# Score blocks regrouped, with one kept in mirrored place; a narrower low part of x; another normaliser at the end

### What is the reference?

```python
e_struct = jnp.einsum('bid,bjd,rd->bijr', hidden, hidden, a_rel)
e_time = jnp.einsum('bijt,rt->bijr', jnp.cos(A_interval[..., None] * time_w), t_rel)
e = jax.nn.leaky_relu(e_struct + e_time, negative_slope=0.2)
sel = jnp.take_along_axis(e, jnp.clip(adj - 1, 0, 4)[..., None], axis=-1)[..., 0]
alpha = jax.nn.softmax(jnp.where((adj >= 1) & (adj <= 5), sel, NEG), axis=-1)
out = _layernorm(hidden + jnp.einsum('bij,bjd->bid', alpha, hidden))
```

### What does the change do?

The 36 blocks are grouped anew: still 12 groups, but blocks (0, 0) and (7, 0) form one, the second multiplied as row 0 by column 7, that is, as its mirror. A fourth number in `SETS` is the distance between the columns of a group. Since block (7, 0) is now held turned, tile 0 masks seven blocks directly and takes the eighth through TensorE, and tile 7 masks two directly, whose mask comes in two DMA transposes, and takes six through TensorE. The transposes of a batch stay 28. `x_lo` loses its two constant columns, so the 8 of 24 attention products that read it are 256 wide. At the end GpSimd computes the inverse root with one power, VectorE applies the norm to all eight tiles as (y + shift) * rstd, and ScalarE applies nothing any more.

```diff
 SETS = [
-    [(1, 0, 2), (0, 0, 1)],
-    [(2, 0, 3)],
-    [(3, 0, 4)],
-    [(4, 0, 3)],
-    [(4, 3, 2), (5, 0, 3)],
-    [(5, 3, 3), (6, 0, 4)],
-    [(6, 4, 3), (7, 0, 4)],
-    [(7, 4, 4)],
+    [(1, 0, 2, 1)],
+    [(2, 0, 3, 1)],
+    [(3, 0, 4, 1)],
+    [(4, 0, 3, 1), (4, 3, 2, 1)],
+    [(5, 0, 3, 1), (5, 3, 3, 1)],
+    [(6, 0, 4, 1), (0, 0, 2, 7)],
+    [(6, 4, 3, 1), (7, 1, 4, 1)],
+    [(7, 5, 3, 1)],
 ]
+STORED = [slice(0, 7), *[slice(c, 8) for c in range(1, 7)], slice(0, 8, 7)]
+TURNED_ROWS = [range(7, 8), *[range(0, c) for c in range(1, 7)], range(1, 7)]
...
-        x_lo = sb("x_lo", [P, 2, TILES, DS], F32R)
+        x_lo = sb("x_lo", [P, 2, TILES, D], F32R)
...
         def block_at(half, row, column):
+            row, column = max(row, column), min(row, column)
             return even_blocks[:, column, row, :] if half == 0 else odd_blocks[:, row, column, :]
...
-                sp.dma_start_transpose(maskT[:, k % MASK_SLOTS, c:TILES, :], bits[:, k % BITS_SLOTS, c * P:N]).then_inc(mask_turned[k % MASK_SLOTS], 16)
+                parts = [slice(0, 1), slice(TILES - 1, TILES)] if c == TILES - 1 else [STORED[c]]
+                for part in parts:
+                    sp.dma_start_transpose(maskT[:, k % MASK_SLOTS, part, :],
+                                           bits[:, k % BITS_SLOTS, part.start * P:part.stop * P]).then_inc(mask_turned[k % MASK_SLOTS], 16)
...
+            def normaliser_of_last(part):
+                first, last = LAST_PARTS[part]
+                pool.wait_ge(y_ready, ALL - TILES + last)
+                pool.tensor_scalar(shift[:, 1, first:last], row_sums[:, TILES + first:TILES + last], -1.0 / D, None, ALU.mult).then_inc(last_mean_ready, 1)
+                pool.wait_ge(squared_ready, ALL - TILES + last)
+                pool.tensor_scalar(squared[:, 1, first:last], squared[:, 1, first:last], 1.0 / D ** 3, EPS, ALU.mult, ALU.add).then_inc(last_var_ready, 1)
+                pool.wait_ge(last_var_ready, part + 1)
+                pool.tensor_tensor(rstd[:, 1, first:last], squared[:, 1, first:last], minus_half[:, first:last], ALU.pow).then_inc(last_norm_ready, 1)
...
-            def normaliser_of_last(part):
-                first, last = LAST_PARTS[part]
-                sums, var = row_sums[:, TILES + first:TILES + last], squared[:, 1, first:last]
-                result = rstd[:, 1, first:last]
-                dve.wait_ge(squared_ready, ALL - TILES + last)
-                for k in range(NEWTON_OPS):
-                    newton_rsqrt(dve, k, result, var, newton_last[:, first:last]).then_inc(last_step, 1)
-                    dve.wait_ge(last_step, part * NEWTON_OPS + (k + 1))
-                dve.scalar_tensor_tensor(out=shift[:, 1, first:last], in0=sums, scalar=-1.0 / D, in1=result,
-                                         op0=ALU.mult, op1=ALU.mult).then_inc(last_norm_ready, 1)
+            def apply_last(part):
+                first, last = LAST_PARTS[part]
+                dve.wait_ge(last_mean_ready, part + 1)
+                dve.wait_ge(last_norm_ready, part + 1)
+                for c in range(first, last):
+                    dve.tensor_scalar(y[:, 1, c, :], y[:, 1, c, :], shift[:, 1, c:c + 1], rstd[:, 1, c:c + 1], ALU.add, ALU.mult).then_inc(last_applied, 1)
...
-                if c == 0:
-                    return
...
-                for a in range(c):
+                for a in TURNED_ROWS[c]:
...
-                    width = max(count, 2) * P
-                    target = ps_scores[:, score_bank(n), 0:width]
-                    columns = slice(column * P, column * P + width)
+                    target = ps_scores[:, score_bank(n), 0:count * P]
...
-                            last = pe.matmul(target, left[:, row, d, :], right[:, half, d, columns],
+                            columns = right[:, half, d, :].rearrange("p (c i) -> p c i", i=P)[:, column:column + (count - 1) * apart + 1:apart, :]
+                            last = pe.matmul(target.rearrange("p (c i) -> p c i", i=P), left[:, row, d, :], columns,
...
-                        last = pe.matmul(ps_o[:, q % 2, 0:DS], left[:, q % 2, a, :], right[:, half, a, :],
+                        width = right.shape[-1]
+                        last = pe.matmul(ps_o[:, q % 2, 0:width], left[:, q % 2, a, :], right[:, half, a, :],
```

More of the change, by code:

```diff
@@ L85, with masks_turned, masks_since, masks_in_pair @@
 MASK_SLOTS = 2
+def masks_turned(k):
+    return sum(2 if m % len(SETS) == len(SETS) - 1 else 1 for m in range(k % MASK_SLOTS, k + 1, MASK_SLOTS))
+def masks_since(j):
+    return sum(2 if m % len(SETS) == len(SETS) - 1 else 1 for m in range(j, j - BITS_SLOTS, -MASK_SLOTS))
+def masks_in_pair(slot):
+    return masks_turned(PAIR - MASK_SLOTS + slot)
 APPLIED = [(), (), (), (), (), (0, 1, 2), (3, 4, 5), (6, 7)]
 LAST_PARTS = [(0, 6), (6, 8)]
-POOL_APPLIES = [(4, 5), (6,)]
-ACT_APPLIES = [(0, 1, 2, 3), (7,)]
 PAIR = 16
@@ L161, in relation_attention @@
         out_of_bounds = sb("out_of_bounds", [P, 2 * TILES + 1])
-        newton_last = sb("newton_last", [P, TILES])
         suspect = sb("suspect", [P, 2])
@@ L176, in relation_attention, with blocks_of_row @@
         odd_blocks = leaky[:, TILES:TILES * (TILES + 1), :].rearrange("p (a c) i -> p a c i", a=TILES)
-        def blocks_of_row(half, row, column, count):
+        def blocks_of_row(half, row, column, count, apart):
+            if apart > 1:
+                return even_blocks[:, 0, 0:TILES:apart, :] if half == 0 else odd_blocks[:, 0:TILES:apart, 0, :]
             if half == 0:
@@ L183, in blocks_of_column @@
         def blocks_of_column(half, column):
+            if column == TILES - 1:
+                return even_blocks[:, 0:TILES:TILES - 1, TILES - 1, :] if half == 0 else odd_blocks[:, TILES - 1, 0:TILES:TILES - 1, :]
             if half == 0:
-                return even_blocks[:, column, column:TILES, :]
-            return odd_blocks[:, column:TILES, column, :]
+                return even_blocks[:, column, STORED[column], :]
+            return odd_blocks[:, STORED[column], column, :]
         def block_at(half, row, column):
+            row, column = max(row, column), min(row, column)
             return even_blocks[:, column, row, :] if half == 0 else odd_blocks[:, row, column, :]
@@ L244, in relation_attention @@
         check_step = sem("check_step")
-        last_step = sem("last_step")
+        last_mean_ready = sem("last_mean_ready")
+        last_var_ready = sem("last_var_ready")
         norm_step = sem("norm_step")
@@ L249, in relation_attention @@
         applied = sem("applied")
-        applied_by_act = sem("applied_by_act")
+        last_applied = sem("last_applied")
         suspect_step = sem("suspect_step")
@@ L400, in _ @@
             for k, (first, last) in enumerate(LAST_PARTS):
-                sp.wait_ge(applied, ALL - TILES + sum(len(tiles) for tiles in POOL_APPLIES[:k + 1]))
-                sp.wait_ge(applied_by_act, sum(len(tiles) for tiles in ACT_APPLIES[:k + 1]))
+                sp.wait_ge(last_applied, last)
                 sp.dma_start(out_blocks[:, ALL - TILES + first:ALL - TILES + last, :], y[:, 1, first:last, :]).then_inc(out_stored[1], 16)
@@ L421, in convert @@
                 until_all(pool, loop, (adj_loaded[j % ADJ_SLOTS], 16 * (j // ADJ_SLOTS + 1), 16 * PAIR // ADJ_SLOTS),
-                          (mask_turned[(j - BITS_SLOTS) % MASK_SLOTS], 16 * ((j - BITS_SLOTS) // MASK_SLOTS + 1), 16 * PAIR // MASK_SLOTS),
-                          (sT_ready, (j - BITS_SLOTS) // TILES * (TILES - 1) + (j - BITS_SLOTS) % TILES, 2 * (TILES - 1)))
+                          (mask_turned[j % MASK_SLOTS], 16 * (masks_turned(j) - masks_since(j)), 16 * masks_in_pair(j % MASK_SLOTS)),
+                          (sT_ready, j - BITS_SLOTS + 1, PAIR))
                 pool.tensor_scalar(bits[:, j % BITS_SLOTS, :], adj_rows[:, j % ADJ_SLOTS, :], -1.0, MASKED, ALU.add, ALU.mult).then_inc(bits_ready, 1)
@@ L431, in split_x, with apply_norm @@
                 until(pool, x_hi_ready, g + 1, loop, PAIR)
-                pool.tensor_tensor(x_lo[:, half, c, 0:D], x_rows[:, g % PAIR, :], x_hi[:, half, c, 0:D].bitcast(F32),
+                pool.tensor_tensor(x_lo[:, half, c, :], x_rows[:, g % PAIR, :], x_hi[:, half, c, 0:D].bitcast(F32),
                                    ALU.subtract).then_inc(x_lo_ready, 1)
-            def apply_norm(g, loop, part=0):
+            def apply_norm(g, loop):
                 half, c = g // TILES % 2, g % TILES
[L437 to L440, removed]
+                until_all(pool, loop, (norm_ready, g // TILES + 1, 2))
                 pool.tensor_scalar(y[:, half, c, :], y[:, half, c, :], rstd[:, half, c:c + 1], shift[:, half, c:c + 1],
@@ L486, in _ @@
             steps(pool, step, -PREP, ALL)
[L487 to L492, removed]
+            for part in range(len(LAST_PARTS)):
+                normaliser_of_last(part)
             check_batch(B - 1, None)
@@ L514, in raise_xT @@
```

(43 more changed lines are left out.)

### Where does the old version spend its time?

How to read it: one execution, slowest core, us unless ns; L and a number is a source line. 1 busy time by engine, 2 the same in 40 slices (tenths; PEclk the granted TensorE clock), 3 DMA queues, 4 the chain that set the end, 5 groups by cost and what they waited for, 6 DMA issues and landing times.

```text
span 717.4 us, 18443 instructions
## 1 busy us (share of the span) xinstructions
PE 694.1 (97%) x5416; PEld 665.7 (93%) x5416; DVE 561.7 (78%) x1297; ACT 528.8 (74%) x1018; POOL 566.9 (79%) x702
## 2 busy tenths in 40 slices
PE   7799999999999999999999999999999999999795
PEld 6699999999999999999999999999999999999694
DVE  4697888778697887878778797887878788786664
ACT  5677787777777776877778778777868778776664
POOL 2656579697896979879797997979979697987971
PEclk9999999999999999999999999999999999999998
DMA  4985557669575685956668585686857659485622
GB/s 132 273 264 173 177 170 194 200 194 236 171 211 195 167 254 157 246 176 179 214 179 231 175 228 182 172 237 169 258 158 197 213 156 263 142 225 142 166 59 89
DMA packets 149729, 136.77 MB, mean 191 GB/s; under 512 B 84160, under 2 KB 133312, under 8 KB 149696
## 3 DMA queue, kind: packets, MB, share of 16 engines
q1 hardware_dynamic: 147968, 136.35, 66.2%
q10 hardware_dynamic: 1728, 0.01, 0.1%
HBM read 100.67 MB, written 16.78 MB: 164 GB/s over the span
## 4 chain that ended last, share of the span: by engine, by line
PE 91%; POOL 3%; DMA 2%; DVE 1%; issue 1%; ACT 0%; ACTq 0%; SPq 0%; POOLq 0%; DVEq 0%
PE ps_o L867 50%; PE ps_scores L845 27%; PE ps_sT L830 7%; PE ps_x L855 4%; PE ps_sT L831 3%; POOL y L441 1%; POOL bits L424 1%; DMA maskT<-bits 1%; DMA x_rows<-in_x_dram 1%; DMA a_cols<-in_L_gnn_a_rel_dram 0%; DVE ax_lo L666 0%; DVE xT_lo L663 0%; POOL x_hi L430 0%; POOL x_lo L432 0%; PE ps_o L875 0%
## 5 line engine op out<-in xcount | busy, mean ns | idle before, releaser
L867 PE MATMUL ps_o<-x_hi,pT_hi 128*128 128x258 f32 x1024 | 299.3, 292 | 5.1 <-POOL x_lo L432 5.1
L867 PE MATMUL ps_o<-x_hi,pT_lo 128*128 128x258 f32 x1024 | 290.5, 284 | 0.0
L867 PE MATMUL ps_o<-x_lo,pT_hi 128*128 128x258 f32 x1024 | 289.5, 283 | 0.0
L545 ACT ACTIVATE leaky<-ps_scores,steep_c 128x256 f32<-128x256 f32 (+2 forms) x192 | 111.7, 584 | 157.8 <-PE ps_scores L845 156.6
L424 POOL TENSOR_SCALAR bits<-adj_rows 128x1024 bf16<-128x1024 int32 x128 | 141.7, 1107 | 91.5 <-PE ps_sT L831 65.1
L867 PEld LDWEIGHTS ps_o<-x_hi,pT_hi 128*128 128x128 f32 x1024 | 194.5, 190 | 6.7 <-POOL x_lo L432 5.4
L867 PEld LDWEIGHTS ps_o<-x_lo,pT_hi 128*128 128x128 f32 x1024 | 195.0, 190 | 0.6
L867 PEld LDWEIGHTS ps_o<-x_hi,pT_lo 128*128 128x128 f32 x1024 | 194.1, 190 | 0.0
L657 DVE TENSOR_TENSOR pT_lo<-probs,pT_hi 128x1024 fp32r<-128x1024 f32 x128 | 174.8, 1366 | 18.2 <-ACT pT_hi L510 10.1
L510 ACT ACTIVATE pT_hi<-probs 128x1024 fp32r<-128x1024 f32 x128 | 134.6, 1052 | 11.2 <-PE ps_o L867 11.2
L845 PE MATMUL ps_scores<-xT_hi,ax_hi 128*128 128x384 f32 (+2 forms) x384 | 132.1, 344 | 7.4 <-DVE ax_lo L666 6.8
(11 more groups left out here) (84 smaller groups left out, 938.4 us busy)
## 6 DMA issues: line engine op xcount, KB each, us to landing
adj_rows<-in_adj_dram SPq DMA_DIRECT2D x128, 512.0 KB, 4.4
x_prep<-in_x_dram SPq DMA_DIRECT2D x64, 256.0 KB, 2.9
x_rows<-in_x_dram SPq DMA_DIRECT2D x64, 256.0 KB, 3.0
out_dram<-y SPq DMA_DIRECT2D x30, 512.0 KB, 3.3
maskT<-bits SPq DMA_TRANSPOSE x128, 3.1
out_dram<-y SPq DMA_DIRECT2D x1, 768.0 KB, 3.7
out_dram<-y SPq DMA_DIRECT2D x1, 256.0 KB, 3.4
a_cols<-in_L_gnn_a_rel_dram ACTq DMA_DIRECT2D x2, 2.5 KB, 2.9
```

The source lines that it names most:

```text
L545: act.activation(blocks_of_row(half, row, column, count), ps_scores[:, score_bank(n), 0:count * P].rearrange("p (c i) -> p c i", i=P), ACT ...
L867: last = pe.matmul(ps_o[:, q % 2, 0:DS], left[:, q % 2, a, :], right[:, half, a, :], start=(a == 0 and m == 0), stop=(a == TILES - 1 and m ...
```

### How long did it take before?

| | |
|---|---|
| median of 3 runs | 722.49 us (721.73 to 722.66) |
| the profiled execution | 719.49 us, its span 717.4 us |
| PE busy | 694.1 us, 97% |
| GpSimd (POOL) busy | 566.9 us, 79% |
| VectorE (DVE) busy | 561.7 us, 78% |
| ScalarE (ACT) busy | 528.8 us, 74% |
| PE share of the chain that ended last | 91% |

### Did it help?

New time over old: 0.9958, so close to no change.

The changed kernel takes 717.62 us (median of 8 runs, 716.72 to 718.41); the kernel before takes 720.51 us beside it (8 runs, 719.35 to 722.66; its first three were the high ones). The ratio is 0.9958, with a 95% interval of 0.9944 to 0.9973: 2.9 us faster, where 7.5 us were forecast. The 715.0 us of the forecast were counted down from the 722.49 us of the first three runs; counted from the 720.51 us beside the changed kernel, they would be 5.5 us. The profiled execution took 717.59 us with a span of 715.7 us, against 719.49 and 717.4 us.

The account below looks back on a forecast made before the run. TensorE was taken to bound the kernel. Savings of 5.6 (regrouping), 0.9 (narrower low part of x) and 1.3 us (new end) sum to 7.8; less 0.3 for opening waits, the forecast was 715.0 us, between 713.0 and 718.5.

Parts of the forecast that it names:

- the two small parts: Low part of x narrowed by two columns, 0.9 us, and the new end of the kernel, 1.3 us.
- The regrouping, to which 5.6 us were given: Score products: one padded block fewer a batch turns a 512 into a 384 in 96 products, 0.058 us each.
- TensorE's cost goes by columns, 0.45 ns each: TensorE products: starts 0.17 us apart for 384 columns, 0.23 for 512, 0.12 for 256, about 0.45 ns a column.
- the narrowed products: Attention products reading the low part of x: two columns cut from 1024 products, 0.9 ns each, 0.9 us.
- A saved column comes off the end, with 0.3 us given back at the start: Whole run: TensorE's savings shorten it, less 0.3 us for opening waits where regrouped sets meet fresh rows of x.
- TensorE at a granted clock of 1.00: Middle of the run: TensorE never idle, at granted clock 1.00, with VectorE, ScalarE and GpSimd busy 76 to 86%.
- What TensorE is spared comes off the end whole: Whole run: time TensorE is spared comes off the end, as long as no helper engine takes over.
- The new end gives 1.3 us: After the last squares: GpSimd's power about 0.9 us with first step, VectorE's eight applies 0.3 us each; 1.3 us earlier.
- The strongest rival, that tile 7's second mask transpose delays VectorE's mask and then TensorE: Each batch: in-order DMA queue delays the mask, TensorE idles 0.7 us, 11 us in all, 726 us; chance of slower 0.04.

### Why was the prediction right and wrong?

The kernel came out 2.9 us faster (717.62 against 720.51 us, ratio 0.9958, interval 0.9944 to 0.9973), on the forecast side, but with under half of the 7.5 us. That the time lies inside the range of 713.0 to 718.5 us is in part luck: the forecast was counted down from 722.49 us, and the kernel before took 2.0 us less than that beside the changed one; 722.49 less the measured 2.9 us would be 719.6 us, outside.

**The main cause of what was measured:** the gain is that of the two small parts, and the regrouping adds nothing that can be measured. With the regrouping of the score blocks undone and the narrow low part of x and the new end kept, the kernel took 717.7 us, ratio 0.9967 (0.9952 to 0.9982), 2.3 us less than the kernel before, where 2.2 us were forecast for the two. The regrouping, to which 5.6 us were given, makes each batch 0.31 us shorter, but gives that back in the opening. Places in a run are told here by ScalarE's copy of a row tile's probabilities, one for each of the 128 tiles: with the regrouping tile 8 comes 3.8 us later, at 79.89 us instead of 76.10, and tile 120 at 667.78 us with it and at 667.89 us without.

*TensorE's cost goes by columns, 0.45 ns each: right.* A batch fell from 42.81 to 42.42 us, by 0.395 us, where 5.6 and 0.9 us in 16 batches make 0.41. The removed padded block is 0.31 of it (0.35 forecast), the narrowed products 0.09 (0.06 forecast, so 1.4 ns a product instead of 0.9). The Trainium skill's page "TensorE: Matmul & The Clock Gate", section "Wait — 56ns, not 53.3ns?", puts the distance of warm products at N / 2.4 GHz plus about 2.5 ns, which makes an estimate of 109 ns for 256 columns; here it is 119 ns, and the measurement decides.

*A saved column comes off the end, with 0.3 us given back at the start: this is the step that failed.* The price holds for the stretch in which TensorE never waits, tiles 8 to 112. In the opening, where TensorE waits for other engines again and again, the regrouping cost 3.6 to 3.8 us by tile 8, read against two profiles with the old groups, and not 0.3. The new grouping puts blocks (4, 3) and (4, 4) one step earlier, so of the two groups multiplied in the next step the second, blocks (5, 3) to (5, 5), needs the PSUM bank of blocks (4, 0) to (4, 2), which VectorE stores only behind the split of tile 0's probabilities and the mask of tile 2. TensorE waited 1.7 us for it. With that order turned round alone, that wait was gone (0.16 us were left, ahead of the group before), tile 3 came at 52.4 instead of 54.9 us, 1.5 us of that from the turned order, and the kernel took 716.8 us.

*TensorE at a granted clock of 1.00: not in the opening.* From 30.0 to 33.4 us it was granted 0.50, half the full clock, after waits of 0.33 and 1.60 us; the kernel before had 1.00 there. With spare transposes in the opening waits the clock stayed at 1.00, tile 3 came 0.9 us earlier and the kernel took 716.6 us. The place of the drop is not fixed: in two other profiles with the new groups it began at 31.3 and at 36.1 us, and in three with the old groups there was none between 26 and 46 us.

The turned order and the spare transposes together gave 714.9 us, ratio 0.9919 (0.9905 to 0.9933), 2.8 us less than the change alone. That this is the forecast 715.0 us is a coincidence: it is a gain of 5.3 us over the kernel before beside it (720.17 us), not of 7.5 us. Neither repair was tried in the kernel before, whose opening has waits too, so how much of the 2.8 us makes good a loss of the regrouping is not shown by time. Of the opening's 3.8 us, 1.7 us are left with both repairs (tile 8 at 77.80 against 76.10 us) and have no run behind them; tile 0's new block through TensorE is a candidate, argued and not shown.

*What TensorE is spared comes off the end whole: wrong for the last batch.* Before the last batch's attention TensorE has no scores left to multiply and waits for GpSimd's split of x. The lead over the kernel before was 2.87 us at tile 121 and 1.21 us at tile 122. Of the 1.66 us, about 0.5 us is the clock: in the kernel before the half clock ended 3.4 us after TensorE resumed, in the changed one 4.5 us after. About 0.9 us is GpSimd's unbroken stretch of work from the normaliser of the batch two before to the last `x_lo`, 24.5 us before and 25.4 us after; it was 25.1 us with the old groups too, so it is not the regrouping's. Splitting x earlier removed the wait for it and put one of 5.5 to 5.8 us elsewhere, with no gain in either kernel (720.33 us, ratio 1.0003, in the kernel before; 718.19 us in the changed one). That wait is again for GpSimd's work: it converted the adjacency of tile 122 1.9 us later, and TensorE went on only behind that tile's mask and exponentials. So another order does not help; what makes GpSimd's stretch longer or shorter stays open, as no run took work away from it. GpSimd's instructions vary a lot: the same `x_hi` takes from 0.40 to 1.46 us in that stretch of the changed kernel, and over the whole run its median is 0.41 us in the kernel before and 1.37 us in the changed one. The Trainium skill's page "SBUF — State Buffer", section "Who interferes with whom", has VectorE instructions with two SBUF inputs contend with GpSimd's reads; the spread would fit that, but no run here took VectorE's work away.

*The new end gives 1.3 us: mechanism right, size too large.* From tile 127's mark to the last apply it took 10.22 us before and 9.27 us after, 0.95 us less; the two-wide power was 0.87 us and its two small steps 0.3 us each (power and first step took 1.26 us together, from 708.63 to 709.89 us, where 0.9 was forecast), and VectorE's eight applies 2.91 us, 0.36 each where 0.3 was assumed. From that mark to the end of the span 0.38 us of it was left in the changed kernel and 0.8 us in the one with the old groups.

*The strongest rival, that tile 7's second mask transpose delays VectorE's mask and then TensorE, did not act.* Between 78 and 632 us (tiles 8 to 112) TensorE waited for nothing, and VectorE 0.6 us in all for a mask, in both kernels; over the whole run VectorE's waits for masks went from 8.8 to 9.4 us.

### What carries over to other kernels?

A price per column holds only for the stretch in which the busiest engine never waits; count the batches of that stretch, and cost the opening and the last batch as chains of their own. When work moves to another step, ask of each PSUM bank who stored its last user and behind what: here a wait of 1.7 us hung on one group's place, and turning the order of two engines' work round gave back 1.5 us of it. Undoing one part (here the regrouping, worth about zero) says more about a compound change than the sum of its terms. And a forecast time that comes true can owe it to a baseline that moved: compare gains, each against a baseline measured beside it.

### What did the runs show of the hardware?

- fp32r products at full clock start 0.119 us apart for 256 columns, 0.174 for 384 and 0.231 for 512, in proportion to the columns; a moving operand in two blocks seven blocks apart costs the same as a contiguous one. Two columns less were worth 1.4 ns a product.
- The granted clock dropped to half in the opening after two waits of 0.33 and 1.60 us, and in the kernel before it did not after one of 1.47 us at the same place (28.3 to 29.8 us). The same code with the same two waits kept 1.00 in another profile and dropped 6 us later, so one profile of an opening doesn't tell where the drop falls. Over 29 runs of the kernel before, the mean granted clock was 0.988 to 0.995, with 720.9 to 723.2 us at 0.988 and 718.1 us at 0.995. Six runs with the waits filled and the order turned lay within 1.1 us, six with the order alone within 3.1 us.
- GpSimd's power is no fixed cost: 0.87 us for two columns, 1.36 us for six, and 1.67 to 1.98 us for eight.
